# Squares of Q and K as two float16 parts, and the output bias on VectorE, in the attention stage of a macaron block

## The edit

ScalarE still squares. VectorE makes of each block of squares a float16 part and the float16 rest of it, and TensorE multiplies both with a float16 matrix of -0.5, after all four R products. The first three squares on ScalarE come ahead of the high half of the attention output. GpSimd's addition of the output bias is gone; VectorE makes it, after the last split. The new parts lie in buffers of the FFN (`xs`, `y_rows[0]`).

```diff
+SQ_MAX = 65504.0
...
+        sq_hi = xs[:, :, :].rearrange("p s d -> p (s d)").bitcast(F16)[:, 0:2 * KD * SEQ].rearrange(
+            "p (k t) -> p k t", k=2 * KD)
+        sq_lo = y_rows[0][:, :, :].rearrange("p s d -> p (s d)").bitcast(F16)[:, 0:2 * KD * SEQ].rearrange(
+            "p (k t) -> p k t", k=2 * KD)
...
-            pool.tensor_scalar(minus_half_head[:, :], same_head[:, :], -0.5, None, ALU.mult).then_inc(s_const, 1)
+            pool.tensor_scalar(minus_half_h[:, :], same_head[:, :], -0.5, None, ALU.mult).then_inc(s_const, 1)
...
-                if r < NBAT:
-                    add_bo(n, h, r)
...
+            def square(n, r, i):
+                c = QK_ORDER[i]
+                act.wait_ge(s_qk, 2 * KD * n + i + 1)
+                if i == 0 and r >= 1:
+                    act.wait_ge(s_fps, 2 * KD * n)
+                nc.scalar.activation(qk2[:, c, :], qk[:, c, :], ACT.Square).then_inc(s_qk2, 1)
...
+                if early:
+                    for i in range(2 * KD - 1):
+                        square(n, r, i)
                 if late:
                     act.wait_ge(s_otp, n)
...
                         nc.scalar.copy(oT_hi[:, k, :], ps[:, k, :]).then_inc(s_ohi, 1)
                 if early:
-                    for i, c in enumerate(QK_ORDER):
-                        act.wait_ge(s_qk, 2 * KD * n + i + 1)
-                        if i == 0 and r >= 1:
-                            act.wait_ge(s_fps, 2 * KD * n)
-                        nc.scalar.activation(qk2[:, c, :], qk[:, c, :], ACT.Square).then_inc(s_qk2, 1)
+                    square(n, r, 2 * KD - 1)
...
                         nc.tensor.matmul(ps[:, 4 + c, :], r_heads[:, :], qk[:, c, :], start=True, stop=False)
-                        pe.wait_ge(s_qk2, 2 * KD * n + QK_ORDER.index(c) + 1)
-                        nc.tensor.matmul(ps[:, 4 + c, :], minus_half_head[:, :], qk2[:, c, :],
+                    for c in range(2 * KD):
+                        pe.wait_ge(s_sqlo, 2 * KD * n + QK_ORDER.index(c) + 1)
+                        nc.tensor.matmul(ps[:, 4 + c, :], minus_half_h[:, :], sq_hi[:, c, :],
+                                         start=False, stop=False)
+                        nc.tensor.matmul(ps[:, 4 + c, :], minus_half_h[:, :], sq_lo[:, c, :],
                                          start=False, stop=True).then_inc(s_fps, 1)
...
+            def split_square(n, i):
+                c = QK_ORDER[i]
+                dve.wait_ge(s_qk2, 2 * KD * n + i + 1)
+                nc.vector.tensor_scalar(sq_hi[:, c, :], qk2[:, c, :], SQ_MAX, None, ALU.min).then_inc(s_sqhi, 1)
+                dve.wait_ge(s_sqhi, 2 * KD * n + i + 1)
+                nc.vector.scalar_tensor_tensor(out=sq_lo[:, c, :], in0=qk2[:, c, :], scalar=SQ_MAX,
+                                               in1=sq_hi[:, c, :], op0=ALU.min,
+                                               op1=ALU.subtract).then_inc(s_sqlo, 1)
...
                         nc.vector.tensor_scalar(qk[:, c, :], ps[:, 4 + c, :], QSCALE / W_SCALE, qk_bias[:, c:c + 1],
                                                 ALU.mult, ALU.add).then_inc(s_qk, 1)
+                        if i in (1, 2):
+                            split_square(n, i - 1)
                 if late:
                     for k in range(KD):
                         dve.wait_ge(s_ohi, KD * b + k + 1)
...
                 if early:
+                    split_square(n, 2)
                     dve.wait_ge(s_vps, n + 1)
...
+                    split_square(n, 3)
+                    if r >= 2:
+                        dve.wait_ge(s_x2, 2 * (n - 1))
+                    nc.vector.tensor_tensor(xb[r % 2][:, :, :], x1[r % 2][:, :, :],
+                                            bo_sb[:, :, :].to_broadcast([P, NJ, D]), ALU.add).then_inc(s_xb, 1)
                 if r < NBAT - 1:
                     norm_shift(n + 1, hn, r + 1)
```

More of the change, by code:

```diff
@@ L65, in macaron_kernel @@
         minus_half_head = sb("minus_half_head", [P, P])
+        minus_half_h = sb("minus_half_h", [P, P], F16)
         rank_i = sb("rank_i", [P, E], I32)
@@ L278, in macaron_kernel @@
         s_qk2 = sem("s_qk2")
+        s_sqhi = sem("s_sqhi")
+        s_sqlo = sem("s_sqlo")
         s_vps = sem("s_vps")
@@ L560, in _ @@
             steps(pool, 0, 0, E - 2, E, slots_out)
[L563 to L572, removed]
             def norm_rstd(n, h, r):
@@ L588, in attend @@
                     norm_rstd(n + 1, h, r + 1)
-                if r < NBAT:
-                    add_bo(n, h, r)
                 if 1 <= r <= NBAT:
                     route_rstd(NBAT + n - 1, NBAT // 2 + hb, NBAT + r - 1)
-            pool.wait_ge(s_bload, 48)
             norm_rstd(0, 0, 0)
```

## The computation

```python
def _feature_map(x, R):
    x = x / math.sqrt(HEAD_DIM)
    proj = jnp.einsum('bhnd,dm->bhnm', x, R)
    sq_norm = jnp.sum(x * x, axis=-1, keepdims=True)
    return jnp.exp(proj - 0.5 * sq_norm)
q = split_heads(x @ Wq.T + bq)
k = split_heads(x @ Wk.T + bk)
v = split_heads(x @ Wv.T + bv)
q_prime = _feature_map(q, R)
k_prime = _feature_map(k, R)
kv = jnp.einsum('bhnd,bhne->bhde', k_prime, v)
z = 1.0 / (jnp.sum(q_prime, axis=-1) + 1e-08)
out = jnp.einsum('bhnd,bhde,bhn->bhne', q_prime, kv, z)
return out @ Wo.T + bo
```

## Baseline

| what | us |
|---|---|
| time before, median of 3 runs (821.98 to 824.91) | 822.49 |
| span of the profiled execution | 821.1 |
| busy in the span: TensorE, VectorE, ScalarE, GpSimd | 728.9, 516.3, 367.8, 286.3 |
| one step of the attention, 398.20 to 426.40 | 28.20 |
| busy in that step: TensorE, VectorE, ScalarE, GpSimd | 27.00, 19.62, 12.28, 8.79 |
| granted TensorE clock in that step | 1.00 of full speed |
| VectorE waits in the step after 411.45: for ScalarE at L1308, TensorE at L1314, GpSimd at L1251 | 0.81, 0.64, 0.71 |
| VectorE waits later in it: for GpSimd at L1050, ScalarE at L1044, TensorE at L1265 | 1.41, 3.58, 0.70 |

### Its profile

How to read it: one execution, slowest core, us unless ns; L and a number is a source line. 1 busy time by engine, 2 the same in 40 slices (tenths; PEclk the granted TensorE clock), 3 DMA queues, 4 the chain that set the end, 5 groups by cost and what they waited for, 6 DMA issues and landing times.

```text
span 821.1 us, 15467 instructions
## 1 busy us (share of the span) xinstructions
PE 728.9 (89%) x5695; PEld 544.0 (66%) x5695; DVE 516.3 (63%) x1166; ACT 367.8 (45%) x591; POOL 286.3 (35%) x253
## 2 busy tenths in 40 slices
PE   3557799999999998999999999987899999999994
PEld 2442588787777875567557665763587787777873
DVE  4890567757766753366668666744567757766751
ACT  3740545633744550434453354332535633744550
POOL 3377233352343232302143134314132352343232
PEclk9559899999999999999999999998999999999998
DMA  9972993332433003511120110011332341433000
GB/s 306 344 243 104 325 347 137 123 137 79 138 104 107 20 9 132 176 37 43 53 78 14 51 51 32 27 37 42 117 98 104 114 143 51 137 113 115 8 1 0
DMA packets 63657, 88.21 MB, mean 107 GB/s; under 512 B 5485, under 2 KB 56049, under 8 KB 63416
## 3 DMA queue, kind: packets, MB, share of 16 engines
q1 hardware_dynamic: 56696, 74.05, 27.3%
q0 software_dynamic: 6912, 13.51, 4.8%
HBM read 59.20 MB, written 38.04 MB: 118 GB/s over the span
## 4 chain that ended last, share of the span: by engine, by line
PE 56%; DVE 18%; issue 10%; POOL 6%; ACT 5%; DMA 3%; SPq 0%; POOLq 0%; DVEq 0%; ACTq 0%
PE ps L865 18%; PE ps L879 17%; PE ps L884 9%; PE ps L773 6%; POOL routed L526 3%; DVE w_lo L1178 3%; DVE xs L1163 2%; DVE r_st L1027 2%; DVE arena L1192 1%; PE ps L984 1%; PE ps L982 1%; ACT r_xn_both L622 1%; ACT rows_first L745 1%; DVE arena L1290 1%; ACT r_xn_both L678 1%
## 5 line engine op out<-in xcount | busy, mean ns | idle before, releaser
L678 ACT ACTIVATE arena<-ps,b_cols 128x640 f16<-128x640 f32 x128 | 101.7, 794 | 197.8 <-PE ps L865 118.0
L1192 DVE TENSOR_TENSOR arena<-r_xn_both,arena 128x640 f16<-128x640 f32 x128 | 123.6, 980 | 67.5 <-ACT r_xn_both L678 67.5
L865 PE MATMUL ps<-xT_hi,w_hi 128*128 128x320 f16 x512 | 111.4, 299 | 0.3 <-DVE xT_lo L1186 0.3
L865 PE MATMUL ps<-xT_hi,w_lo 128*128 128x320 f16 x512 | 111.4, 299 | 0.0
L865 PE MATMUL ps<-xT_lo,w_hi 128*128 128x320 f16 x512 | 111.4, 299 | 0.0
L678 ACT ACTIVATE r_xn_both<-ps,b_cols 128x640 f32<-128x640 f32 x128 | 101.1, 790 | 0.0
L879 PE MATMUL ps<-w_hi,arena 128*128 128x256 f16 x640 | 83.1, 273 | 15.6 <-DVE w_lo L1178 13.0
L551 POOL DMA_INDIRECT out_dram<-y_rows,y_idx x40 | 41.2, 1029 | 152.7 <-DVE y_rows L1207 129.5
L551 POOL DMA_INDIRECT x_rows<-y_rows,y_idx x40 | 41.1, 1027 | 152.5 <-DVE y_rows L1207 129.8
L541 POOL TENSOR_SCALAR w_hi<-w_sb 128x1024 f16<-128x1024 f32 x32 | 88.6, 2799 | 0.3
L1201 DVE SCALAR_TENSOR_TENSOR y_b<-ps,b_sb 128x256 f32<-128x256 f32 x80 | 34.0, 425 | 78.8 <-PE ps L884 78.8
(11 more groups left out here) (157 smaller groups left out, 1278.0 us busy)
## 6 DMA issues: line engine op xcount, KB each, us to landing
w_sb<-in_L_ffn_w_dram SPq DMA_DIRECT2D x32, 1024.0 KB, 6.2
routed<-filler SPq DMA_DIRECT2D x2, 5200.0 KB, 29.4
xe<-routed SPq DMA_DIRECT2D x14, 650.0 KB, 4.2
rows_first<-in_L_attn_x_dram SPq DMA_DIRECT2D x8, 512.0 KB, 8.0
out_dram<-rows SPq DMA_DIRECT2D x8, 512.0 KB, 3.1
x<-x_rows SPq DMA_DIRECT2D x7, 512.0 KB, 4.5
b_sb<-in_L_ffn_b_dram SPq DMA_DIRECT2D x1, 1024.0 KB
xe<-routed SPq DMA_DIRECT2D x2, 390.0 KB, 3.5
```

What stands on the lines that cost most here:

```text
L678: nc.scalar.activation(dst.rearrange("p (a t) -> p a t", a=2), ps[:, b:b + 2, 0:HALF], ACT.Relu, scale=H_SCALE / W_SCALE, bias=b1_cols[:, ...
L865: mm = nc.tensor.matmul(ps[:, b + a, 0:HALF], w_part[:, k, m * P:(m + 1) * P], x_part[:, k, a * HALF:(a + 1) * HALF], start=(k == 0 and i ...
L1192: nc.vector.tensor_tensor(hT_lo[:, m, :], h_full[:, m % 2, :], hT_hi[:, m, :], ALU.subtract).then_inc(s_hlo, 1)
```

## Expected

TensorE set the pace at 28.2 us a batch, but VectorE's added passes would delay the next normalization: seven batches times 2 us, less about 1.5 us gained in the first, is +12.5 us, giving 835 us, range 826 to 844.

## Timing with the edit

New time over old: 1.0245, so slower.

The changed kernel took 843.79 us (median of 4 runs, 840.24 to 845.11) against 823.39 us (median of 4, 821.98 to 824.91): 1.0245 times as long, 95% interval 1.0217 to 1.0272. The profiled executions have spans of 841.3 and 821.1 us, 20.2 us apart.

What follows compares the result with a forecast made beforehand.

Steps and rivals of the forecast that it cites:

- The direction and the cause: Attention stage: slower, chance 0.78; VectorE's passes delay the next normalization, so TensorE's gain turns into a wait.
- The saving on TensorE: Attention stage: four float32 products a batch, 3.4 us, become eight float16 ones, 1.9 us; 1.5 us a batch would go.
- The price of VectorE: Route to the next step: splits 4.4 to 5.4 us, bias about 1.2; net, residual sum ends some 2 us later.
- a 128x4 operation: On VectorE: took 2.23 us beside GpSimd's addition, against 0.17 elsewhere; this stall was to go.
- filled waits: On VectorE: 2.2 us of its waits are filled by the new passes, paying back part of their cost.
- The first batch: Attention stage, first of eight batches: gains about 1.5 us, taken off the loss of the other seven.
- The projection's wait: TensorE's output projection may wait about 1 us for the low half of the attention output.
- The bias: Bias addition over 1024 columns costs VectorE about 1.2 us; GpSimd's addition of 2.34 us goes.
- the end of a stall: Removing GpSimd's addition ends the stall of VectorE's 128x4 operation, 2.23 us beside it against 0.17 elsewhere.

## Looking back

### Why the prediction was right, and where its steps were off

**The direction and the cause held.** The forecast was that VectorE's passes lie on the round through residual sum, statistics, GpSimd, ScalarE's normalization and TensorE's transposes, so that what TensorE saves turns into a wait: 835 us, range 826 to 844. Measured: 843.79, just inside. The main cause of the loss is VectorE's work for the splits, 4.55 us a step (four passes of 437 and four of 701 ns) on that round. It is shown by the kernel in which only VectorE's second passes were left out (TensorE multiplied the first part twice instead) and all else of the change was kept: 817.97 us instead of 843.79. Of the 20 us lost, 7 come from a TensorE clock that fell behind the new wait; most of the other 13 are the longer round itself.

**The saving on TensorE was real and not kept.** The estimate, 1.9 us a step for the eight float16 products, was near: they follow each other every 0.216 us, 1.73 us in all. TensorE then waits 1.8 us for the normalized rows.

**The price of VectorE was over-sized.** The residual sum was to end some 2 us later in a step; measured from the first read of Q and K it ended 1.13 us later (11.99 us against 10.86). From the start of the rows' transposes it ended 2.4 us later, but the rest of that is VectorE's longer wait for K'V and, in this step, the 0.35 us at the routing indices, which were not in the sum. The prices of the parts were good: 4.55 us for the splits, 1.22 for the bias (about 1.2), and a 128x4 operation back from 2.23 to 0.15 us. The forecast's 4.4 to 5.4 for the splits has a slip in it: four times 0.65 and 0.4 to 0.7 is 4.2 to 5.4. With the 2.16 us of filled waits the measured parts add up to 1.5 us, so the sum was rounded up. The other 0.4 us is that passes overlap: several records end about 0.08 us after the next pass has started (450.28 against 450.20).

**What the prediction missed is the clock.** It took TensorE's wait as free of consequences. But the wait of 1.8 us, and the rows' transposes that then come at ScalarE's pace, are followed by a granted clock of 0.56 on the next transposes: 1.97 and 1.67 us instead of 1.09 and 1.04, on the very round that sets the step. With eight idle-time products put in that wait the granted clock stayed at 1.00 up to the last step, and the kernel took 836.77 us instead of 843.79: 7 us, over a third of the 20 us lost. That the median still lies inside the range is in part luck: VectorE's part came out some 6 us smaller over seven steps (1.13 a step, not 2), and the clock, which was not in the sum, added 7.

The Trainium skill, page "TensorE: Matmul & The Clock Gate", section "What's actually happening", says that the clock is gated by how busy the array has recently been. The traces here agree: the clock fell where TensorE had been waiting, and did not fall where the same wait was filled.

**The first batch gained nothing.** The forecast gave it 1.5 us. From its first transposes to those of the second batch (L909 to L909) it took 20.82 us instead of 20.37. VectorE's passes delay its small operation that releases ScalarE's next normalization, which starts 15.46 us after those first transposes instead of 13.26. The exponentials stand behind that on ScalarE, and TensorE waited 2.46 us for them instead of 0.69.

**The projection's wait was there and cost nothing.** It came to 1.0 us a step, as forecast. The projection's products still ended 1.5 us before the residual sum read them (456.86 and 458.39). With the first two splits moved behind the low half this wait vanished, TensorE's waits for the normalized rows rose from 13.8 to 26.6 us, and the kernel took 848.71 us; VectorE's part of a step grew there as well, by 0.5 us, so this run alone does not price the wait.

**The bias came out even.** The prediction counted the end of a stall as paying for the move. With the addition back on GpSimd the kernel took 843.05 us, since GpSimd's addition then ran for 1.0 of its 2.34 us beside a VectorE read from PSUM, which kept its 1.22 us, and stalled a split's first pass by only 1.3 us (1.75 for 0.41) in the step read for it. Over the kernel the stalls came to 8.6 us, and the pass that VectorE was spared to 9.7. The stall was a matter of what stood next to the addition, not of the addition alone.

The Trainium skill, page "SBUF — State Buffer", section "Who interferes with whom", says that VectorE and GpSimd share a pair of ports, which `tensor_scalar` can take in its two-port modes. The trace agrees: the first pass took 1.75 us beside GpSimd's addition and 0.41 without it.

The last step, in which no new batch begins, grew most, by 3.75 us (24.95 from 21.20), and the trace shows where: from the start of the rows' transposes to VectorE's operation on K'V it took 8.87 us instead of 5.20. The rows' transposes had to wait for ScalarE (1.82 us for the eight instead of 1.04), and behind them the granted clock was 0.53 (557.70 to 564.22), against 1.00 before, so that the products of K'V were busy for 3.78 us instead of 2.05.

What stays open: 0.35 us at the last operation on the routing indices, in one step of the seven.

### What to carry to other kernels

Work that moves to an idle-looking engine has to be judged by the round that closes the loop, not by the engine's share of busy time: VectorE was busy for 63% of the span before the change, and still its passes set the step once they outgrew its own waits. When an engine other than TensorE takes over the pace, TensorE's new waits can cost its clock as well, and the slow instructions are those that come right behind the wait; cheap products that fill it are a test of that. And before a wait is designed away, ask whether the engine would only wait later.

### What the runs showed that I had not expected

After a wait of 1.78 us, and transposes that were themselves paced by ScalarE (TensorE busy for 1.75 of 2.45 us), the granted clock fell to 0.56. With VectorE's second passes left out the wait was 0.37 us in four steps; the clock fell in two of them (0.57 and 0.55 in the windows behind it) and stayed at 1.00 in the other two. So the same code runs steps of 26.96 and of 27.75 us.

A VectorE pass with one input in SBUF and float16 output (`tensor_scalar`) took 437 ns for 512 columns, a pass with two inputs (`scalar_tensor_tensor`) 701. The Trainium skill, page "VectorE: DVE Perf Modes", section "The perf-mode tier table (the rule you actually need)", has `tensor_scalar` on float32 in SBUF at twice the rate of `tensor_tensor`, for 2048 elements. The two-input pass here is another operation than `tensor_tensor`, so these rows agree in direction only; with 512 columns the ratio is 1.6.
